# A four-layer graph network: the engines' tile loops, rolled or written out in full

### What is the reference?

```python
edge_index = jnp.stack([src, dst])
x = _layernorm(x + _L0_gnn_ref(x, W1, b1, W2, b2, edge_index, 16))      # edge MLP: relu(feat @ W1 + b1) @ W2, mean over edges
x = _layernorm(x + _L1_gnn_ref(x, W, a_src, a_dst, ..., edge_index))    # attention with 8 heads
x = _layernorm(x + _L2_gnn_ref(x, Wv, bv, wq, bq, wk, bk, src, dst))    # attention with scalar scores
x = _layernorm(x + _L3_gnn_ref(x, edge_index, W_conv, b_conv, W_lin, b_lin))  # graph convolution, then a linear map
```

### What does the change do?

The number of peeled bodies becomes the number of all bodies in every stream. The loop is then never written, and every tile has constant addresses and wait values.

```diff
     bodies = tiles // unroll
-    peeled = min(bodies, peeled or 1 + -(-lag // unroll))
+    peeled = bodies
     for j in range(peeled * unroll):
         step(j // unroll, j % unroll)
     if bodies > peeled:
```

### Where does the old version spend its time?

The page is one execution under the profiler, slowest core; times in us unless marked ns, Lnnn a source line. Parts: engine busy times, 40 slices in busy tenths (PEclk is TensorE's granted clock), DMA queues, the critical chain, the costliest instruction groups (busy, mean ns, idle before and its releaser), DMA issues. The chain is left out here.

```text
span 4773.8 us, 109726 instructions
## 1 busy us (share of the span) xinstructions
PE 3614.3 (76%) x18943; PEld 2841.3 (60%) x18943; DVE 3713.4 (78%) x15732; ACT 2360.0 (49%) x5576; POOL 2472.5 (52%) x3623
## 2 busy tenths in 40 slices
PE   3889989999868888886988883799400677777776
PEld 3778878788745555554666662577300566566665
DVE  4667777777789998895666667899766899977776
ACT  0334334344357777774555552455443455544444
POOL 2666666666656650003666661233476233367776
PEclk7999999999978998887999997899755899989988
DMA  2465443333323333332444440677676688866675
GB/s 70 89 95 94 90 95 94 90 96 96 92 100 133 124 127 125 122 122 94 129 126 126 126 125 30 189 240 240 191 210 193 202 261 262 246 203 200 206 211 166
DMA packets 576962, 695.40 MB, mean 146 GB/s; under 512 B 95754, under 2 KB 509297, under 8 KB 576655
## 3 DMA queue, kind: packets, MB, share of 16 engines
q1 hardware_dynamic: 441806, 518.65, 35.4%
q0 software_dynamic: 78400, 122.53, 11.8%
q10 hardware_dynamic: 56448, 51.41, 3.2%
HBM read 492.74 MB, written 257.12 MB: 157 GB/s over the span
## 5 line engine op out<-in xcount | busy, mean ns | idle before, releaser
L684 PE MATMUL bank<-w,mlp_x_high 128*128 128x512 f32 x1568 | 521.0, 414 | 0.0
L973 PE MATMUL bank<-w_res,main_x3T 128*128 128x256 f32 x1560 | 498.1, 447 | 0.0
L1759 PE MATMUL bank<-w_gcn,gn_aggT 128*128 128x256 f32 x784 | 238.0, 431 | 146.3 <-DVE gn_y L1796 145.8
L973 PEld LDWEIGHTS bank<-w_res,main_x3T 128*128 128x128 f32 x1560 | 296.2, 211 | 82.1 <-issue 14.7
L1613 POOL TENSOR_TENSOR sc_res<-sc_rows,bl_all 128x256 f32<-128x256 f32 x196 | 148.5, 758 | 337.6 <-ACT sc_rows L592 337.6
L684 PEld LDWEIGHTS bank<-w,mlp_x_high 128*128 128x128 f32 x1568 | 290.0, 195 | 55.1
L1417 POOL TENSOR_TENSOR gc_msg<-gc_h,score 128x256 f32<-128x256 f32 x196 | 121.3, 619 | 376.8 <-PE bank L1458 241.3
L684 PE MATMUL bank<-w,mlp_x_low 128*128 128x512 f32 x784 | 316.0, 403 | 0.0
L684 PE MATMUL bank<-w,mlp_a_high 128*128 128x256 f32 x1568 | 306.7, 293 | 2.0 <-DVE mlp_a_low L753 2.0
L648 POOL DMA_INDIRECT node_map<-mlp_map_val,mlp_map_at x196 | 212.7, 1085 | 183.5 <-POOL mlp_map_val L646 145.6
L1040 POOL DMA_INDIRECT gs_xs<-state,gs_idx x196 | 205.6, 1049 | 179.0 <-POOL gs_idx L1098 168.0
(11 more groups left out here) (405 smaller groups left out, 12588.5 us busy)
## 6 DMA issues: line engine op xcount, KB each, us to landing
main_xin<-x SPq DMA_DIRECT2D x78, 640.0 KB
out<-main_yrows SPq DMA_DIRECT2D x78, 640.0 KB
x_src<-mlp_xs SPq DMA_DIRECT2D x196, 128.0 KB
state<-mlp_rows SPq DMA_DIRECT2D x196, 128.0 KB
gs_xs<-x_src SPq DMA_DIRECT2D x196, 128.0 KB
h_src<-gs_h SPq DMA_DIRECT2D x196, 128.0 KB
gc_h<-h_src SPq DMA_DIRECT2D x196, 128.0 KB
gc_own<-state SPq DMA_DIRECT2D x196, 128.0 KB
```

Source lines behind the costliest of these rows:

```text
L684: ins = pe.matmul(out_ap, a, b, start=c == 0 and j == 0, stop=c == len(high) - 1 and j == 2)
L973: ins = pe.matmul(y, x3T[:, k.pair, c, :], m.w_res[:, c, :], start=False, stop=c == FC - 1)
L1759: ins = pe.matmul(p_out[k.pair][:, 0:FEAT], aggT[:, k.pair, c, :], m.w_gcn[:, c, :], start=c == 0, stop=c == FC - 1)
```

### How long did it take before?

| | |
|---|---|
| time, median of 3 runs | 4779.14 us (4774.84 to 4782.83) |
| span of the profiled execution | 4773.8 us |
| instructions | 109726 |
| TensorE matmul busy | 3614.3 us (76%) |
| VectorE busy | 3713.4 us (78%) |
| ScalarE busy | 2360.0 us (49%) |
| GpSimd busy | 2472.5 us (52%) |
| DMA traffic | 695.40 MB, mean 146 GB/s |
| instruction queues q14 and q8 | 2.22 MB and 0.59 MB |

### What was expected?

No one engine was taken to bound the program; each stage has its own limit. Gains of 48 + 30 + 20 + 22 = 120 us took 4779 to 4659 us; predicted 4660 us, range 4590 to 4745.

### Did it help?

Run time went down by 1.4%.

The kernel with every tile written out takes 4710.54 us (median of 4 runs, 4707.01 to 4714.60), the kernel before, with a fourth run added to its three, 4776.99 us. The ratio is 0.9862, 95% interval 0.9848 to 0.9876: 66 us faster.

A forecast was written before the change was run, and what follows sets the result against it.

The forecast's parts named there:

- the main mechanism: All stages' loops: writing out removes the loop's turn and the register arithmetic; the visible turn was to give 120 us.
- 48 for the GCN: Last stage: looped body 41.2 us against 37.2 us peeled, 4.0 us a body, 12 bodies, 48 us on GpSimd's path.
- 20 for the edge MLP: Edge MLP: VectorE waits 38.0 us in 10 turns, but GpSimd paces most tiles; 20 us taken.
- 22 for the two score stages: GAT scores and scalar scores: they go at the pace of GpSimd's gathers; 22 us for both, estimated at 1 us a turn.
- the two sums: Scalar sum and GAT sum: VectorE busy for 440 of 445 us in the scalar sum, so turns cost nearly nothing in both.
- The forecast's 33.2 us in 11: Stage of untouched nodes: VectorE's wait at the loop's turns, 33.2 us in 11 turns.
- The forecast of 30 us for this stage: Stage of untouched nodes: VectorE, the busiest engine, waits 33.2 us in its turns; 30 us taken as gain.
- register work costs nothing: Looped tiles: removing register work gives nothing, as GpSimd's gaps are 0.31 us in peeled and looped tiles alike.
- The way to a slower kernel: Code fetch falls behind, stalls stay, the two sums get 24 of 3.8 us: 4870 us; chance of slower 0.11.

### Why was the prediction right, and where it was off?

The forecast was 4660 us, 4590 to 4745; it came to 4710.54. The direction and the main mechanism held: a loop's turn is a stall, and it pays to remove it on the engine that sets a stage's pace. The gain of 119 us that was forecast is 66 us. Three terms, 90 us together (48 for the GCN, 20 for the edge MLP, 22 for the two score stages), gave 11 us, hardly any of it clear of the 3 us or so by which a stage's time scatters to either side. Against that, the two sums gave 19 us that were not forecast, and the untouched nodes 8 us more than forecast. That the time lies well inside the range is in part luck: without these two it would have been about 4737 us.

**The main cause.** The stage of untouched nodes fell from 832.6 to 794.9 us, 37.7 of the 66 us. VectorE is its busiest engine, 747 of the 833 us, and after each of the 10 jumps back to the head of its loop it stood still for 2.9 to 3.7 us, with a packet of code arriving meanwhile: 32.9 us in ten turns. The forecast's 33.2 us in 11 hold one wait of 0.3 us behind the loop. With VectorE's stream alone written out the stage took 801.1 us and the kernel 4737.43 us beside 4769.39; with the loop kept and only its closing jump announced ahead, VectorE's stall fell from 33.2 to 8.5 us and the stage to 808.9 us. The forecast of 30 us for this stage was right in kind and near in size.

**The step that failed: 48 us in the GCN.** It was worked out as 41.2 us for a looped body, the distance of two stalls in the chain of waits, less 14 peeled tiles at 2.66 us, the distance of two gathers on GpSimd. But 2.66 us is the distance of neighbours. In every 7 tiles GpSimd also copies the indices of its gathers and of its scatters, and waits for each copy; 7 tiles take 20.4 us written out, a body 40.8, and 20.6 and 41.2 us in the loop. The loop was already at GpSimd's pace. The two stalls were VectorE's, not GpSimd's; VectorE's turns of some 4.7 us (42.1 us in 9 waits) fell into time that it would have waited anyway, and the stage won 3.9 us. Two results show this. With VectorE's stream written out in another stage, these stalls were gone from the GCN too, with all its loops in place, and the stage took 597.1 us beside 596.7. And with the scatter left out, which takes half of GpSimd's work from it, writing the stage out won 56.9 us instead of 3.9.

**Edge MLP, 20 us forecast, nothing clear of scatter won.** The mechanism was named (GpSimd paces the stage) and then not followed to its end. VectorE's 38.0 us of stall are gone, but the stage took 1273.6 us, no less than the 1270.2 to 1273.4 us in six other kernels that kept its loops. GpSimd is busy or in its own short waits for 1194 of 1236 us there. No run took GpSimd's work away, so that it paces this stage, and not TensorE, which is busy for 1107 us, is read from the trace only.

**GAT scores and scalar scores, 22 us forecast, 3.5 won, within scatter.** The 1 us a turn was a guess at GpSimd's own turn, and no such price shows: written out, the two stages took 703.9 and 294.0 us, in six other kernels that kept their loops 703.7 to 709.6 and 294.0 to 297.4. What sets their pace was not tried.

**The two sums, nothing forecast: 15.1 and 3.9 us won.** It was said that register work costs nothing because GpSimd's gaps are 0.31 us in looped and peeled tiles alike. That was read between DMA issues, most of which don't wait for another engine. In the GAT sum GpSimd's multiply is released by TensorE in a ring of waits, and in the loop one more instruction stands between the release and the multiply: 0.24 instead of 0.15 us on each tile, 168 looped tiles, 15.1 us (168 x 0.09). With that operand alone made constant, in the loop, the stage took 373.4 us instead of 387.9; with the operand of VectorE's compare constant it stayed at 387.8. That VectorE sets the pace because it is busy nearly all the time, as the forecast held, was wrong for this stage: its first compare, itself unchanged, took 0.38 us in the median before and 0.30 us with the multiply's operand constant, so even its busy time was not all its own work. What won the 3.9 us of the scalar sum was not tried.

**The way to a slower kernel** was that more code to fetch would bring stalls to stages that had none. Code traffic doubled, 2.81 to 5.90 MB, and none of the seven stages became longer. Code that runs straight ahead arrived in time for VectorE in this kernel: its longest wait on "issue" is 0.5 us over all stages, and 0.2 us in the scalar sum, where the data queues are 85% busy.

### What carries over to other kernels?

Here a loop's dear turn showed as a wait on "issue" on the first counted operation of the body, 3.3 us on average in the untouched nodes and 4.7 us in the GCN, once a body at most, and as packets of code on the instruction queue. Removing it won 31.5 us where VectorE set the pace and nothing in the GCN (596.7 and 597.1 us), where GpSimd did. So first find that pace over a whole body, with everything that is done only every few tiles, and not from two neighbouring operations. Where a ring of waits goes round several engines, look at the distance from the release to the released operation: in the GAT sum the instruction that prepared a register operand behind the wait cost 0.09 us on every tile. To cure a dear turn, writing out one stream of one stage gave half of what writing out the whole program gave, 32 of 66 us.

### What did the runs show of the hardware that was not expected?

Whether a loop's turn stalls depends on more than the loop itself. The GCN's loop on VectorE stood still for 42.1 us in the kernel before, 43.0 us with the hint in another stage, 40.3 and 50.9 us with the two constant columns. It did not stall at all in the one kernel in which VectorE's code ahead of it had grown, by writing out the untouched nodes; there the code packets in 350 us of the stage fell from 43 to 1. The loop was the same. That is one kernel, and whether the place of the loop's code is the cause no run shows.

A hint of the coming jump took most of a turn's stall away, not all: of 3.3 us 0.57 us stayed, at each of 10 turns. One stall of 2.8 us came up behind the loop, where before had 0.3 us, in code that runs straight ahead.

In the GAT sum VectorE's first compare of 128x128 lasts until about the end of GpSimd's multiply beside it: in the median tile the second compare began within 0.01 us of that end in the looped, the written-out and both constant-column kernels. No run separated the two engines, so that the one blocks the other is not shown. GpSimd's multiply takes 0.62 us in all four, and the second compare 0.27 us; the first compare took 0.38 us in the median in the kernel before and with VectorE's constant column, 0.30 us written out and with GpSimd's constant column.
